# Last stage of a fused GNN and mixture-of-experts kernel: four slots for gathered rows and for output tiles, weighted additions split

### What is the reference?

```python
top_v, top_i = jax.lax.top_k(gate_probs, TOP_K)          # TOP_K = 4 of E = 16
top_v = jax.nn.softmax(top_v, axis=-1)
combine = jnp.einsum('tk,tke->te', top_v, jax.nn.one_hot(top_i, E, dtype=x.dtype))
for e in range(E):
    routed = routed + combine[:, e:e + 1] * _mlp(x, re_w1[e], re_b1[e], re_w2[e], re_b2[e])
for j in range(SHARED):                                   # SHARED = 2
    shared = shared + _mlp(x, se_w1[j], se_b1[j], se_w2[j], se_b2[j])
shared = shared / SHARED
return (routed + shared).reshape(b, s, h)
...
x = x + _L0_ffn_ref(_layernorm(x, axis=-1)[None], ...)[0]
```

### What was edited?

`yk` gets four slots and moves from `arena` to the place of `b2r`, the routed experts' second bias, which is no longer read by then. `acc`, `idx4` and the semaphores `s_yk` and `s_ost` get four too, so a gather for tile t waits for the addition in tile t - 4, and `base` for the store of two superblocks back. In VectorE's step the odd tile's additions are split: two stay between the low parts of units 0, 1 and 2, 3, and two move behind `low_s`. VectorE's loop now holds two steps and GpSimd's four tiles.

```diff
         ve2 = sb("ve2", [P, 2], F32)
         r2 = sb("r2", [P, 2], F32)
         nb2 = sb("nb2", [P, 2], F32)
-        idx4 = sb("idx4", [P, 2, TOP], I32)
+        idx4 = sb("idx4", [P, 4, TOP], I32)
         idx2 = sb("idx2", [P, 2, 2], I32)
         start_f = sb("start_f", [1, EXPERTS + 3], F32)
         start_i = sb("start_i", [1, EXPERTS + 3], I32)
...
             ((2, 4 * WL), F16), ((EXPERTS, D), F32), ((2, 2, 2 * D), F16), ((2, 2 * D), F16), ((2, 2, KD, P), F16),
             ((KH, SB), F32), ((KH, SB), F16), ((KH, SB), F16), ((2, 2, D), F32), ((2, 2, 2 * D), F16)])
-        yk, x1r, acc, gs_s, hhs, hls = views(arena, [
-            ((2, TOP, D), F32), ((2, D), F32), ((2, D), F32), ((UNITS, SB), F32), ((UNITS, SB), F16), ((UNITS, SB), F16)])
+        yk = b2r.rearrange("p e d -> p (e d)").rearrange("p (a k d) -> p a k d", a=4, k=TOP)
+        x1r, acc, gs_s, hhs, hls = views(arena, [
+            ((2, D), F32), ((4, D), F32), ((UNITS, SB), F32), ((UNITS, SB), F16), ((UNITS, SB), F16)])
         half_unscale = wex_f[:, 5:6]
         assert KH == 2
...
-        s_yk0 = sem("s_yk0")
-        s_yk1 = sem("s_yk1")
+        s_yk = [sem(f"s_yk{j}") for j in range(4)]
...
-        s_ost0 = sem("s_ost0")
-        s_ost1 = sem("s_ost1")
+        s_ost = [sem(f"s_ost{j}") for j in range(4)]
...
                     sp.wait_ge(s_l2, done)
                     sp.dma_start(wsb[:, j, :], wtab[bass.ds(2 * i + j, 1)].rearrange("e p n -> p (e n)")).then_inc(s_wl[j], 16)
-            def store_out(t, q):
+            def store_out(t, q, par):
                 sp.wait_ge(s_yused, TOP * t + TOP)
-                sp.dma_start(xt(out, t), acc[:, q, :]).then_inc(s_ost[q], 16)
+                sp.dma_start(xt(out, t), acc[:, 2 * par + q, :]).then_inc(s_ost[2 * par + q], 16)
             def refill(s, w, xs_nq, x1_nq):
                 if xs_nq:
...
                     sp.wait_ge(s_base, 2 * s + q + 1)
                     load_x1(2 * s + q, q)
                 for q in range(2):
-                    store_out(2 * s - 2 + q, q)
+                    store_out(2 * s - 2 + q, q, w)
             with sp.Fori(1, SHARED_SB // 2) as h:
                 for j in range(2):
                     refill(2 * h + j - 1, j, 2, 2)
             refill(SHARED_SB - 2, 0, 1, 2)
             refill(SHARED_SB - 1, 1, 0, 1)
-            store_out(T - 1, 0)
-            for j in range(2):
-                sp.wait_ge(s_ost[j], 16 * ((T + 1 - j) // 2))
+            store_out(T - 1, 0, 0)
+            for j in range(4):
+                sp.wait_ge(s_ost[j], 16 * ((T + 3 - j) // 4))
         @block.gpsimd
         def _(pool):
...
             def gather4(t, j, wait):
                 if wait:
-                    pool.wait_ge(s_yk[j], 32 * (t - 2 - j) + 64)
+                    pool.wait_ge(s_yk[j], 16 * (t - j))
                     pool.sem_inc(s_go, 1)
                 pool.tensor_copy(idx4[:, j, :], slot_i[:, bass.ds(t, 1), :].rearrange("p a k -> p (a k)")).then_inc(s_i4, 1)
                 pool.wait_ge(s_i4, t + 1)
...
                 for k in range(TOP):
                     if wait:
-                        pool.wait_ge(s_yused, TOP * (t - 2) + k + 1)
+                        pool.wait_ge(s_yused, TOP * (t - 4) + k + 1)
                         pool.sem_inc(s_go, 1)
                     pool.indirect_dma_start(yk[:, j, k, :], None, btab, bass.IndirectOffsetOnAxis(ap=idx4[:, j, k:k + 1], axis=0)).then_inc(s_yk[j], 16)
-            for t in range(2):
+            for t in range(4):
                 gather4(t, t, False)
-            with pool.Fori(1, T // 2) as h:
-                for j in range(2):
-                    gather4(2 * h + j, j, True)
+            with pool.Fori(1, T // 4) as h:
+                for j in range(4):
+                    gather4(4 * h + j, j, True)
             gather4(T - 1, 0, True)
         @block.vector
...
                     dve.wait_ge(s_shh, UNITS * s + u + 1)
                     nc.vector.scalar_tensor_tensor(hls[:, u, 0:nq * P], gs_s[:, u, 0:nq * P], scale_h, hhs[:, u, 0:nq * P], ALU.mult, ALU.subtract).then_inc(s_shl, 1)
-            def base(s, nq, wait):
+            def base(s, par, nq, wait):
                 dve.wait_ge(s_sl2, s + 1)
                 for q in range(nq):
                     dve.wait_ge(s_fl[q], 16 * s + 16)
                     if wait:
-                        dve.wait_ge(s_ost[q], 16 * s)
-                    V.scalar_tensor_tensor(acc[:, q, :], bank[4 + q][:, :], half_unscale, x1r[:, q, :], ALU.mult, ALU.add).then_inc(s_base, 1)
-
-            def choices(s, q):
-
-                t = 2 * s + q
-                dve.wait_ge(s_yk[q], 64 * s + 64)
+                        dve.wait_ge(s_ost[2 * par + q], 8 * (s - par))
+                    V.scalar_tensor_tensor(acc[:, 2 * par + q, :], bank[4 + q][:, :], half_unscale, x1r[:, q, :], ALU.mult, ALU.add).then_inc(s_base, 1)
+
+            def choices(s, par, q, ks):
+
+                t, j = 2 * s + q, 2 * par + q
+                dve.wait_ge(s_yk[j], 16 * (t - j) + 64)
                 dve.wait_ge(s_base, t + 3)
-                for k in range(TOP):
+                for k in ks:
                     if k:
                         dve.wait_ge(s_yused, TOP * t + k)
-                    V.scalar_tensor_tensor(acc[:, q, :], yk[:, q, k, :], wk[:, bass.ds(t, 1), k:k + 1].rearrange("p a k -> p (a k)"), acc[:, q, :],
+                    V.scalar_tensor_tensor(acc[:, j, :], yk[:, j, k, :], wk[:, bass.ds(t, 1), k:k + 1].rearrange("p a k -> p (a k)"), acc[:, j, :],
                                            ALU.mult, ALU.add).then_inc(s_yused, 1)
-            def step_s(s, nq, next_nq, wait):
-                base(s - 1, 2, wait)
-                choices(s - 1, 0)
+            def step_s(s, par, nq, next_nq, wait):
+                base(s - 1, 1 - par, 2, wait)
+                choices(s - 1, 1 - par, 0, range(TOP))
                 hidden_s(s, range(0, KH), nq)
-                choices(s - 1, 1)
+                choices(s - 1, 1 - par, 1, range(0, TOP // 2))
                 hidden_s(s, range(KH, UNITS), nq)
                 low_s(s + 1, next_nq)
+                choices(s - 1, 1 - par, 1, range(TOP // 2, TOP))
             low_s(0, 2)
             hidden_s(0, range(UNITS), 2)
             low_s(1, 2)
-            step_s(1, 2, 2, False)
-            with dve.Fori(2, SHARED_SB - 2) as s:
-                step_s(s, 2, 2, True)
-            step_s(SHARED_SB - 2, 2, 1, True)
-            step_s(SHARED_SB - 1, 1, 0, True)
-            base(SHARED_SB - 1, 1, True)
-            choices(SHARED_SB - 1, 0)
+            step_s(1, 1, 2, 2, False)
+            step_s(2, 0, 2, 2, False)
+            with dve.Fori(1, SHARED_SB // 2 - 1) as h:
+                step_s(2 * h + 1, 1, 2, 2, True)
+                step_s(2 * h + 2, 0, 2, 2, True)
+            step_s(SHARED_SB - 2, 1, 2, 1, True)
+            step_s(SHARED_SB - 1, 0, 1, 0, True)
+            base(SHARED_SB - 1, 0, 1, True)
+            choices(SHARED_SB - 1, 0, 0, range(TOP))
         @block.scalar
         def _(act):
```

More of the change, by code:

```diff
@@ L49 @@
 MAX_FROM, SPLIT_FROM = 2, 29
-assert ROUTED_SB % 2 == 0 and SHARED == 2 and EXPERTS % 2 == 0 and T == 2 * SHARED_SB - 1 and SHARED_SB % 2 == 1 and KH * D == WL and SPLIT_FROM % 2 == 1 and MAX_FROM == 2 and SPLIT_FROM >= MAX_FROM + NE + 4 and SPLIT_FROM + NE + 2 == T
+assert ROUTED_SB % 2 == 0 and SHARED == 2 and EXPERTS % 2 == 0 and T == 2 * SHARED_SB - 1 and T % 4 == 1 and EXPERTS == 4 * TOP and SHARED_SB % 2 == 1 and KH * D == WL and SPLIT_FROM % 2 == 1 and MAX_FROM == 2 and SPLIT_FROM >= MAX_FROM + NE + 4 and SPLIT_FROM + NE + 2 == T
 assert GROUPS == 4 and 2 * RB <= 512
@@ L302, in gnn_ffn @@
         s_yused = sem("s_yused")
-        s_ost0 = sem("s_ost0")
-        s_ost1 = sem("s_ost1")
+        s_ost = [sem(f"s_ost{j}") for j in range(4)]
         s_wraw, s_wst, s_xr, s_x1st, s_xnst = [s_wraw0, s_wraw1], [s_wst0, s_wst1], [s_xr0, s_xr1], [s_x1st0, s_x1st1], [s_xnst0, s_xnst1]
-        s_wl, s_bst, s_yk, s_fl, s_ost = [s_wl0, s_wl1], [s_bst0, s_bst1], [s_yk0, s_yk1], [s_fl0, s_fl1], [s_ost0, s_ost1]
+        s_wl, s_bst, s_fl = [s_wl0, s_wl1], [s_bst0, s_bst1], [s_fl0, s_fl1]
         s_dst = sem("s_dst")
```

### What did one profiled run look like?

One profiled execution on the slowest core, in us unless ns is written; L12 is line 12 of the kernel. 1 busy time (PEld: TensorE's weight loads), 2 busy tenths in 40 slices (PEclk: granted clock), 3 DMA queues, 4 the chain that ended last, 5 costly groups with the idle time before them and its releaser, 6 DMA issues.

```text
span 2836.5 us, 59253 instructions
## 1 busy us (share of the span) xinstructions
PE 2103.0 (74%) x13332; PEld 1313.2 (46%) x13333; DVE 1733.3 (61%) x4396; ACT 889.5 (31%) x1823; POOL 1401.8 (49%) x1532
## 2 busy tenths in 40 slices
PE   7406776666666666666578708699999999988887
PEld 7402333333333323333366602367667766756554
DVE  8674555454435555554488889466665655657767
ACT  8360111110100010110377600245544544534333
POOL 1217777776666776677244400233333333357665
PEclk9999999999999999999655555699999999999999
DMA  6077777787767888887244430565665665568887
GB/s 216 0 255 231 254 250 254 251 260 209 222 201 224 276 277 279 277 260 251 75 165 157 159 122 0 192 201 181 199 197 187 192 197 188 194 222 284 263 274 237
DMA packets 232904, 590.85 MB, mean 208 GB/s; under 512 B 30640, under 2 KB 49968, under 8 KB 228144
## 3 DMA queue, kind: packets, MB, share of 16 engines
q0 software_dynamic: 99840, 327.24, 37.8%
q1 hardware_dynamic: 66816, 139.34, 14.0%
q10 hardware_dynamic: 66224, 124.01, 12.4%
HBM read 455.20 MB, written 135.27 MB: 208 GB/s over the span
## 4 chain that ended last, share of the span: by engine, by line
PE 37%; issue 18%; DMA 17%; DVE 15%; POOL 8%; DVEq 3%; ACT 2%; POOLq 0%; ACTq 0%; SPq 0%
DMA arena<-ytab,idx 12%; PE bank L1480 10%; PE bank L1498 10%; PE bank L1354 8%; POOL arena L519 4%; PE bank L1467 4%; DMA arena<-btab,idx 3%; DVE arena L1067 2%; POOL arena L599 2%; POOL r L527 2%; PE bank L1317 2%; PE bank L1370 1%; DVE sel L744 1%; DVE st L834 1%; DVE arena L832 1%
## 5 line engine op out<-in xcount | busy, mean ns | idle before, releaser
L519 POOL DMA_INDIRECT arena<-ytab,idx x832 | 809.5, 973 | 418.9 <-DVE sel L744 258.3
L1354 PE MATMUL bank<-arena,sel 128*128 x1664 | 515.7, 395 | 271.3 <-issue 204.8
L1354 PEld LDWEIGHTS bank<-arena,sel 128*128 x1664 | 160.2, 96 | 625.9 <-issue 576.9
L1480 PE MATMUL bank<-big 128*128 128x256 f16 (+1 forms) x3792 | 437.2, 273 | 13.7 <-issue 12.3
L743 DVE COPY idx<-src_i x832 | 127.8, 154 | 480.9 <-PE bank L1354 356.0
L1480 PEld LDWEIGHTS bank<-big 128*128 128x128 f16 x3792 | 369.6, 98 | 90.5 <-issue 19.7
L1498 PE MATMUL bank<-big 128*128 128x512 f16 x1296 | 297.4, 379 | 0.4 <-DVE big L1002 0.4
L744 DVE TENSOR_SCALAR sel<-iota,tbase,dst_f 128x128 f16 x832 | 280.0, 337 | 0.7
L570 POOL DMA_INDIRECT big<-xntab,idx x220 | 211.0, 959 | 124.4 <-POOL idx L566 89.0
L1142 ACT ACTIVATE agg_ts<-bank 128x512 f32<-128x512 f32 x49 | 29.3, 597 | 753.4 <-PE bank L1363 753.4
L566 POOL COPY idx<-wraw 128x2 int32 (+1 forms) x110 | 20.1, 182 | 487.0 <-DVE big L992 332.3
(11 more groups left out here) (258 smaller groups left out, 2803.5 us busy)
## 6 DMA issues: line engine op xcount, KB each, us to landing
btab<-big ACTq DMA_DIRECT2D x108, 512.0 KB, 4.6
wraw<-in_w ACTq DMA_DIRECT2D x68, 512.0 KB, 7.1
wtab<-wspl ACTq DMA_DIRECT2D x18, 1024.0 KB, 6.0
big<-wtab SPq DMA_DIRECT2D x18, 1024.0 KB, 5.0
arena<-ytab,idx POOLq DMA_INDIRECT x832, 3.7
big<-in_x SPq DMA_DIRECT2D x7, 1792.0 KB, 18.4
ytab<-arena SPq DMA_DIRECT2D x49, 256.0 KB, 2.0
yself<-ytab ACTq DMA_DIRECT2D x49, 256.0 KB
```

The source lines that it names most:

```text
L519: pool.indirect_dma_start(rows[:, k, :], None, ytab, bass.IndirectOffsetOnAxis(ap=idx[:, k:k + 1], axis=0)).then_inc(s_gather[q], 16)
L1354: mm = nc.tensor.matmul(agg_b[par][:, :], w, rows_flat[:, bass.ds(slot * (2 * D) + part * D, D)], start=False, stop=False)
L1480: mm = nc.tensor.matmul(o, w1_parts[:, u, k, m * P:(m + 1) * P], x_hl[:, 0:nq, v, k, :], start=(k == 0 and u == 0 and v == 0), stop=(k == ...
```

### How fast was the old version?

| | before |
|---|---|
| median of 3 runs (lowest to highest) | 2838.75 us (2837.07 to 2840.56) |
| profiled execution, its own time | 2838.28 us |
| its span in the profile | 2836.5 us |
| busy over the whole span: PE, DVE, ACT, POOL | 2103.0, 1733.3, 889.5, 1401.8 us |
| 2700 to 2800 us, busy: PE, DVE, ACT, POOL | 86.71, 69.96, 38.83, 68.19 us |
| 2700 to 2800 us: granted clock, DMA share, GB/s | 0.97, 0.84, 271 |
| 2500 to 2820 us, PEld at L1538 waiting for DVE L1048 | 49.6 us, 24 times, longest 3.4 |
| 2500 to 2820 us, DVE L1067 waiting for the gather's DMA | 16.6 us, 18 times, longest 2.0 |

### What was predicted before the run?

The prediction took GpSimd's work to bound the last stage, and took 12.7 us of its slot waits off the kernel's time: 2838.75 - 12.7 = 2826 us, with 2815 to 2835 us in 8 of 10 cases.

### Faster or slower?

Change in run time: -0.7%.

The changed kernel takes 2816.09 us (median of 6 runs, 2810.29 to 2819.14), the kernel before in the same comparison 2834.74 us (2829.53 to 2840.56). The ratio is 0.993, 95% interval 0.9913 to 0.9947: faster by 18.7 us, and by 15 to 25 us by the interval (0.53% and 0.87% of 2834.74).

What follows compares the result with a forecast made beforehand.

Steps and rivals of the forecast that it cites:

- Step 1: Last stage: GpSimd's 331.5 us is its length; about 319 us after the change still sets the end.
- TensorE's own pace: Last stage: superblocks that nothing held up began 11.5 us apart, against 13.5 us each over the stage.
- Step 2: Last stage: of 58.2 us in GpSimd's 46 slot waits, 45.5 us stay behind index copies and 12.7 us go.
- less meeting with VectorE: Last stage: gathers might meet VectorE less, mean 1028 ns against median 948, some 16 us over 196.
- Step 3: Last stage: TensorE's second layer starts earlier, but VectorE then waits for gathered rows and TensorE for VectorE; no size given.
- Step 4: Last stage: DMA engines, 84% busy, lengthen landings and issues; 0.1 us more per gather is 20 us, so about 2846 us.

### Why the direction was right, and the size too small

**What the change did.** It gave GpSimd four slots for gathered tiles, so that a gather waits for the addition four tiles back and not two. That is the cause of the gain: with the four slots alone the kernel took 2814.24 us (ratio 0.9915), and when in that kernel only the gathers were made to wait for the addition two tiles back again, it took 2835.64 us (ratio 0.9998). In the profiled executions of these two the last stage took 322.8 and 346.1 us. The whole change took 2816.09 us against 2834.74 us (ratio 0.993, 0.9913 to 0.9947).

**Step 1, GpSimd's work sets the stage.** The prediction held that GpSimd was nearly full in the last stage, 331.5 us of gathers, copies and gaps, and that about 319 us would be left. After the change it was 318.0 us, and the profiled stage fell from 340.3 to 327.0 us, 13.3 us for the 12.7 us foretold. So far the step held, but it was only half the truth. With 36 of 49 index copies taken away, about 36 us of GpSimd's time by an estimate from the rows (0.32 us of copy, and a gap of 0.99 us that becomes one of 0.30 us), the kernel stayed at 2814.73 us. TensorE then waited 26.8 us for its input rows, which SyncE loads behind a store that waits for VectorE's last additions, and these loads were 31.9% of the chain of waits in the stage's middle. With those loads moved ahead alone the kernel took 2811.42 us; with both, 2784.15 us, the stage 35.6 us shorter than the change's. There were two limits side by side, not one. With both gone TensorE was 100% busy in the stage's middle and set its length, 291.4 us or 11.9 us per two tiles; the prediction had read TensorE's own pace as 11.5 us.

**Step 2, the size: 12.7 us.** This is the term that was too small. The prediction took 12.7 us off the kernel's time; the change took off 18.7 us (15 to 25), which put the median at the lower end of the range of 2815 to 2835 us. The term has two faults. First, the prediction took all 46 waits under VectorE's name as waits behind an index copy, of which 0.99 us each stays. By the timeline only 40 were; the other 6 stood before a gather that follows a gather, where 0.30 us stays, and one of them was a wait of 3.41 us for a slot. So 58.2 - 40 x 0.99 - 6 x 0.30 = 16.8 us could go, and the idle time before gathers fell by 15.3 us (109.9 to 94.6). Second, it left the copies' 20.0 us and the gathers' 201.6 us as they were. The copies fell to 15.5 us and the gathers grew to 207.9 us. That the stage's 13.3 us came out so near 12.7 us is therefore in part luck, as 2.6 us more of idle time and 4.5 us of copies stood against 6.3 us of gathers.

The two kernels that differ only in the gathers' moments show the same with larger numbers: 23.3 us of stage, of which 18.7 us are idle time before gathers (112.9 to 94.2) and 9.3 us copies (21.2 to 11.9), while the gathers grew by 4.7 us (202.6 to 207.3). With the old moments 31 of the 49 index copies began while VectorE was in one of its weighted additions and took 556 ns in the mean; with the new ones 22 did and took 292 ns. The others took 218 and 202 ns. So fewer copies meet an addition, and those that do are held up less; what decides how long one is held up is not shown (9 and 16 of them took under 250 ns). The prediction named less meeting with VectorE as a possible gain, but on the gathers, where it went the other way (mean 1028 to 1061 ns).

**The remainder.** Of the 22 us between the two profiled executions 8.7 us lie ahead of the last stage, where no instruction was changed. In the profiled runs of all eight kernels the last stage began at 2487.5 to 2497.3 us; the two kernels with the old sizes began last, at 2496.2 and 2497.3 us. But the kernel with the new sizes and the old gather moments began it at 2489.8 us, took 5.8 us longer for it than the kernel before, and had the same median. So whether the new layout moves the early stages by some microseconds is not settled, and neither is where the rest of the 18.7 us beyond the last stage's 13.3 us comes from; the granted clock there differs between executions (0.94 before, 1.00 after, in 1050 to 1200 us).

**Step 3, the split gives nothing because the gathers take it back.** Right in the outcome: without the split the kernel took 2814.24 us (ratio 0.9887 to 0.9943), with it 2816.09 us (0.9913 to 0.9947), which is no clear difference. The way was not the one foretold, more waiting of VectorE for gathered rows and of TensorE for VectorE. The waits for low parts did fall (43.2 to 8.3 us of TensorE's idle time), yet VectorE's wait for gathered rows rose only from 18.8 to 23.9 us; most of it went into a new wait, 24.2 us for the next input rows, which the prediction did not see. It comes from SyncE's order: the load of the input rows stands behind the store of the odd tile, which waits for the last addition, now at the end of VectorE's step; the load's landing also grew, from 5.2 to 6.8 us. With the split but the load moved ahead of the stores, the wait was gone, and only then did the foretold way appear: VectorE waited 41.5 us for gathered rows and TensorE 31.0 us for low parts, and the kernel took 2811.42 us. The split alone, with two slots, made the kernel slower, 2842.84 us (ratio 1.002, 1.0006 to 1.0033): `base` waited 24.6 us for the stores of the two output tiles (0.4 us before), and GpSimd's idle time before gathers rose from 109.9 to 122.8 us.

**Step 4, the slower end: DMA engines too busy.** It did not come. Their share in 2600 to 2700 us rose from 0.83 to 0.85 (0.87 foretold), and with both edits they ran at 0.94 and 319 GB/s while TensorE was 100% busy. A gather's issue did grow, from 1028 to 1061 ns in the mean, 6 us in all; the slower end needed 100 ns more per gather.

### What carries over to other kernels?

Deeper buffers pay when the engine that fills them is nearly full and still waits for a slot; find that by adding its busy time, its fixed gaps and its waits over the stage. When you take the fixed gap out of a wait, look at each wait's place, since the gap behind a copy (0.99 us here) is not the gap behind a gather (0.30 us). Then test the gain by putting back only the moment of the wait. When work is moved later on one engine, look at every in-order queue that waits for it: here a store held up an unrelated load behind it, and moving the load showed its worth only together with less work for GpSimd. If removing a limit gives nothing, look for its twin before calling it harmless.

### What did the runs show of the hardware?

TensorE can pay for a wait twice. In the kernel before, the half of a second layer that followed a wait of 2.4 us ran slower than the half ahead of it (timeline, then the granted clock of three stretches):

```profile
2728.40 2.75 PE L1538 MATMUL bank<-big,arena 128*128 128x512 f16 x12
...
2733.57 4.45 PE L1538 MATMUL bank<-big,arena 128*128 128x512 f16 x12 [2.42 <-DVE arena L1048]
```

```profile
core 0: us, PE busy (x) PEld busy (x) DVE busy (x) ACT busy (x) POOL busy (x), PEclk, DMA share, GB/s
2720.00:2733.00 13.00, 11.15 (x88) 7.64 (x85) 8.71 (x15) 5.26 (x10) 9.20 (x10) 1.00 0.86 276
2733.50:2737.50 4.00, 3.93 (x11) 1.46 (x12) 1.07 (x4) 0.00 (x0) 3.09 (x4) 0.57 0.82 280
2738.00:2743.00 5.00, 5.00 (x49) 4.48 (x47) 4.32 (x7) 3.13 (x6) 1.88 (x4) 1.00 0.79 242
```

The same 12 matmuls took 4.45 us instead of 2.75 us, at a granted clock of 0.57, close to the lower level of 1.2 GHz, and 1.00 (2.4 GHz) again right behind. Most waits cost no clock. Of the 25 waits before this line in the last stage only three were followed by slower matmuls (after 2.42, 2.28 and 2.14 us), and after waits of 2.45 us (until 2533.71) and 2.86 us (until 2803.36) the 12 matmuls took 2.76 us; what decides between them is not shown here. The kernel with both edits, whose TensorE does not wait between 2500 and 2700 us, kept 1.00 there.

An index copy on GpSimd meets VectorE (timeline of the kernel before: the copies L591 and the VectorE instructions beside them):

```profile
2716.62 2.59 DVE L1067 SCALAR_TENSOR_TENSOR arena<-arena,wraw 128x512 f32<-128x512 f32 x3 [0.15 <-DVE arena L1067]
...
2718.53 0.72 POOL L591 COPY idx<-wraw 128x4 int32 x1
...
2738.11 0.19 POOL L591 COPY idx<-wraw 128x4 int32 x1
2738.23 1.41 DVE L1057 SCALAR_TENSOR_TENSOR arena<-bank,wex_f,arena 128x512 f32<-128x512 f32 x2 [3.66 <-PE bank L1538]
```

The same copy took 0.72 us while additions ran (2716.62 to 2719.21) and 0.19 us at 2738.11, with none under way. The Trainium skill, "SBUF — State Buffer", section "Who interferes with whom", says that a VectorE instruction with two SBUF inputs contends with a GpSimd instruction that reads SBUF. This trace agrees: the addition (L1067) reads two arrays of SBUF, and the copy, which reads its indices there, took 0.72 us beside it. But not every copy that begins during an addition is held up: in the kernel before, 14 of 37 such copies took under 250 ns.
